# The memory layer's input normed and turned inside each group, with a path ring of seven buffers

## The diff under test

The loop over the groups goes. `layer3_input` becomes a third back layer: its steps are woven into the passes of front and back, right behind level 3's attention, and the last group's stand at the end of the pass with the back alone. It reads the state from `h_all` in place of a copy of it, and uses PSUM bank 3. `input_all` now lives through the whole program; the ring of path products has seven buffers in place of eight, and the wide weights are staged in another region while loading. The three strings that weave front and back are new.

```diff
--- before.py
+++ after.py
@@ -43,7 +43,7 @@
 BASE = TREE_DEPTH - 3
 RUNS = 2 ** BASE // RUN
 SUBSETS = ((4,), (4, 5), (4, 5, 6), (4, 6), (5,), (5, 6), (6,))
-CHUNK_RING = 8
+CHUNK_RING = 7
 WPIECE = 32
 HEADS = 8
 KEYS = 64
@@ -926,10 +926,11 @@
     loaded, wide_loaded, cleared, high, low, ready, own = (m.sem("weights_" + x) for x in (
         "packed", "wide", "constants", "high", "low", "differences", "dve"))
     columns = sum(split_columns().values())
-    stage_wide = m.shared[:, 0:columns]
+
+    stage_wide = m.room[:].rearrange("p k t -> p (k t)")[:, 3 * TOK:3 * TOK + columns]
     buffers = 4
     piece_loaded = [m.sem(f"tree_weights_loaded_{i}") for i in range(buffers)]
-    stage = m.shared[:, columns:columns + buffers * WPIECE * F].rearrange("p (k n f) -> p k n f", k=buffers, f=F)
+    stage = m.shared[:, 0:buffers * WPIECE * F].rearrange("p (k n f) -> p k n f", k=buffers, f=F)
     pieces = 2 ** (TREE_DEPTH + 1) // WPIECE
 
     def load_piece(queue, i, half):
@@ -1421,47 +1422,50 @@
 def layer3_input(nc, m, g):
 
     s = m.back_stream
-    norm = Norm(m, s, "l3i", s.h, s.n, s.nT, split=True)
+    state = m.h_all[:, bass.ts(g, GS * F)].rearrange("p (b f) -> p b f", b=GS)
+    norm = Norm(m, s, "l3i", state, s.n, s.nT, bank=3, split=True)
     own = m.sem("l3i_dve")
-    mine = m.input_all[:, bass.ts(g, TOK)]
-    with nc.Block() as block:
-        @block.tensor
-        def _(pe):
-            norm.pe_turn_twice(pe)
-
-        @block.scalar
-        def _(a):
-            norm.act_root(a)
-            a.wait_ge(norm.inps, 1)
-            a.copy(mine, m.ps[:, 0, :]).then_inc(norm.high, 1)
-
-        @block.vector
-        def _(v):
-            link = chain_of(v, own)
-            link(v.tensor_copy(s.h[:].rearrange("p b f -> p (b f)"), m.h_all[:, bass.ts(g, GS * F)]))
-            norm.dve_moments(v, link)
-            norm.dve_scale(v, link).then_inc(norm.normed, 1)
-            v.wait_ge(norm.high, 1)
-            low = m.input_all[F:128, bass.ts(g, TOK)]
-            v.tensor_tensor(low, m.ps[F:128, 0, :], low, ALU.subtract).then_inc(norm.low, 1)
-            v.wait_ge(norm.low, 1)
+
+    def tensor(pe):
+        yield 5
+        norm.pe_turn_twice(pe)
+
+    def scalar(a):
+        yield 2
+        norm.act_root(a)
+        yield 6.5
+        a.wait_ge(norm.inps, 1)
+        a.copy(m.input_all[:, bass.ts(g, TOK)], m.ps[:, 3, :]).then_inc(norm.high, 1)
+
+    def vector(v):
+        link = chain_of(v, own)
+        yield 0
+        norm.dve_moments(v, link)
+        yield 3.3
+        norm.dve_scale(v, link).then_inc(norm.normed, 1)
+        yield 8
+        v.wait_ge(norm.high, 1)
+        low = m.input_all[F:128, bass.ts(g, TOK)]
+        link(v.tensor_tensor(low, m.ps[F:128, 3, :], low, ALU.subtract))
+
+    return Programs(tensor, scalar, vector)
 
 
 
 ORDER = {
     "tensor":
-        "bbbbbbfbbbbbbbbbbfbfffbbbbfbfbbbbbfbbffbbbbbfbfbffbfbbffbffbfffbbbbfbfbfbbbfbfbbbbbbbfbbfbfbfbfbffbf"
-        "fffffffffffffffffffbbbbfbbbbbfbfffbfffffbfbbffbbbffbbffbbbbbbbbbbbbffbbbffbbbfffbfb",
+        "bbbfbbbbbbbbfbfffbbbbffbbfbffbbbfbbfbbffbbbfbbbffbffbffbfbbbbfbbfbfbbbfbfbbbbbbbbfbffbbbfbbfbffbffbf"
+        "fffbbbbbbbbbbbffbffffffffffffbbbfbbfbbfbbffffffffbbfbfbffbbbffbbbffbbbbffbbbfbfbbffb",
     "scalar":
-        "bbbbbbfbbbbbbbffbfbbfbbbfbbfffbbffffffffffffffbbfffffffffbbffbbbffbffbffbbfbbfbbbbfbfbbfbf",
+        "bbbbfbbbbfbbfbfbbfbbfbfffbfbbfbffbbbffffffffffffffbbfffbbbbbfbbfbbffbbfbfbbffbfffbfbffbfbfbb",
     "vector":
-        "bbfffbbbbfbbbbfbfbfbfbfbbbbffbbbfffbfbfbfbfbbbbbbbfbfbffbffbfbbbbfbbfbbffbfffbbbbffbfbffffffffffffff"
-        "bbffbffffffbffbbffbbffbbbbffbbbbbbfffbfffbffbf",
+        "bfbffbfbfbfbfbbffbbbbbffbbffbfbfbffbfbbbbbfbfbfbfbbbffbfbbbbfbbfbffbfbfbfbbfffbbbbbbbfbffbbfbffffffb"
+        "ffbbffbbffbbffffffbbffbffbffbbffbfffbffbfbfbfbbbf",
 }
 
 FRONT = ((0, layer0_tokens), (13.5, layer0_attention), (32, layer0_mixture), (57, layer1_attention), (76, layer1_mixture),
          (113, layer2_attention))
-BACK = ((0, layer2_tree), (98, layer3_attention))
+BACK = ((0, layer2_tree), (98, layer3_attention), (135, layer3_input))
 LAST = 1000
 
 
@@ -2120,6 +2124,7 @@
         m.dram = {"win": win, "table": table, "head": head}
         m.ps = ctx.enter_context(nc.psum_tensor("ps", [128, BANKS, 512], F32))
         m.h_all = sb(ctx, "h_all", [128, SEQS * F])
+        m.input_all = sb(ctx, "input_all", [128, SEQS * T], F16)
         m.back_stream = Stream(ctx, nc, "back")
         m.ident16 = sb(ctx, "ident16", [128, 128], F16)
         cols = pack_columns()
@@ -2189,7 +2194,6 @@
             sems.clear()
             with ExitStack() as phase:
                 sems_of = phase
-                m.input_all = sb(phase, "input_all", [128, SEQS * T], F16)
                 m.table = sb(phase, "table", [128, TABLES, CHUNKS * 2 * F])
                 m.front = sb(phase, "front", [128, 256])
                 m.scaled = sb(phase, "scaled", [128, 128])
@@ -2236,9 +2240,6 @@
                     def _(v):
                         v.memset(m.shift[:, 0:1], -SHIFT)
                         v.memset(m.shift[:, 1:2], SHIFT)
-                with nc.Fori(0, groups) as g:
-                    layer3_input(nc, m, g)
-                    nc.all_engine_barrier(sems_to_clear=used())
                 lay = Memory3(m, groups, heads)
                 first_front(nc, m, lay)
                 nc.all_engine_barrier(sems_to_clear=used())
```

## What the kernel has to compute

```python
h = _L0_tok_ref(x, ...)                                    # convolution, stride 2: 256 -> 128 tokens
h = h + _L0_attn_ref(_layernorm(h), ...)
h = h + _L0_ffn_ref(_layernorm(h), ...)                    # mixture of experts
h = h + _L1_attn_ref(_layernorm(h), ...)
h = h + _L1_ffn_ref(_layernorm(h), ...)                    # mixture of experts
h = h + _L2_attn_ref(_layernorm(h), ...)
h = h + _L2_ffn_ref(_layernorm(h), ...)                    # tree of depth 7, 255 nodes
h = h + _L3_attn_ref(_layernorm(h), ...)                   # 8 heads, no softmax, causal
h = h + _L3_ffn_ref(_layernorm(h), ...)                    # product-key memory, then attention

def _layernorm(x, axis=-1, eps=1e-05):
    m = jnp.mean(x, axis=axis, keepdims=True)
    v = jnp.var(x, axis=axis, keepdims=True)
    return (x - m) / jnp.sqrt(v + eps)
```

## Where the time went without the edit

| | us |
|---|---|
| median of 3 runs | 4474.49 |
| lowest, highest run | 4453.47, 4475.43 |
| the profiled execution | 4449.38 |
| its span | 4447.6 |
| TensorE (PE) busy | 4012.9 (90%) |
| VectorE (DVE) busy | 3169.0 (71%) |
| ScalarE (ACT) busy | 2189.7 (49%) |
| TensorE's granted clock, mean of the execution | 0.936 |

### One profiled run, no edit

How to read it: one execution, slowest core, us unless ns; L and a number is a source line. 1 busy time by engine, 2 the same in 40 slices (tenths; PEclk the granted TensorE clock), 3 DMA queues, 4 the chain that set the end, 5 groups by cost and what they waited for, 6 DMA issues and landing times. The chain is left out here.

```text
span 4447.6 us, 54233 instructions
## 1 busy us (share of the span) xinstructions
PE 4012.9 (90%) x18144; PEld 2224.1 (50%) x18144; DVE 3169.0 (71%) x8796; ACT 2189.7 (49%) x3717; POOL 127.7 (3%) x268
## 2 busy tenths in 40 slices
PE   0679879798897984799999999999999999999998
PEld 0455556555555553355555455555455554455554
DVE  5366766767576664677787787777777777777776
ACT  2234343543444421455655555555555555555654
POOL 0000000000000000000000000000000000000000
PEclk9979878898897987799999999999999999999999
DMA  4000000000000000000000000000000000000000
GB/s 115 0 7 7 1 7 1 7 1 7 7 1 7 1 7 3 26 22 5 24 5 4 24 5 5 23 5 3 24 5 5 23 4 5 24 4 5 24 5 12
DMA packets 23345, 51.79 MB, mean 12 GB/s; under 512 B 10880, under 2 KB 19328, under 8 KB 20608
## 3 DMA queue, kind: packets, MB, share of 16 engines
q1 hardware_dynamic: 22720, 45.87, 3.4%
q10 hardware_dynamic: 320, 2.10, 0.2%
HBM read 46.91 MB, written 1.05 MB: 11 GB/s over the span
## 5 line engine op out<-in xcount | busy, mean ns | idle before, releaser
L1629 PE MATMUL ps<-wts,table 128*128 128x512 f32 x4096 | 1929.7, 594 | 0.0
L1703 ACT ACTIVATE exps<-ps,shift 128x1024 f32<-128x1024 f32 x1024 | 1140.1, 1114 | 1085.2 <-PE ps L1615 1085.2
L1748 DVE SCALAR_TENSOR_TENSOR wts<-ps,exps 128x1024 f32<-128x1024 f32 x1024 | 1253.9, 1224 | 544.9 <-issue 192.5
L1629 PEld LDWEIGHTS ps<-wts,table 128*128 128x128 f32 x4096 | 781.1, 191 | 643.5 <-issue 493.7
L1615 PE MATMUL ps<-mixes,sel 128*128 128x512 f16 x2048 | 616.0, 383 | 27.1 <-issue 14.4
L1078 PE MATMUL ps<-path,tree_w 128*128 128x512 f16 x2040 | 484.4, 387 | 17.9 <-DVE path L1263 16.8
L1615 PEld LDWEIGHTS ps<-mixes,sel 128*128 128x128 f16 x2048 | 185.7, 100 | 354.7 <-issue 312.6
L1078 PEld LDWEIGHTS ps<-path,tree_w 128*128 128x128 f16 x2040 | 198.9, 100 | 252.1 <-issue 20.4
L1257 DVE TENSOR_TENSOR path<-path,turn 128x2048 f16<-128x2048 f16 x224 | 267.8, 1222 | 44.0 <-PE ps L1078 40.2
L614 DVE TENSOR_TENSOR room<-room,ps 128x512 f32<-128x512 f32 x96 | 66.1, 688 | 152.1 <-PE ps L503 152.0
L1725 POOL COPY x<-input_all 128x512 f16<-128x512 f16 x66 | 40.3, 611 | 3785.4 <-PE ps L1569 1793.8
(11 more groups left out here) (276 smaller groups left out, 4876.5 us busy)
## 6 DMA issues: line engine op xcount, KB each, us to landing
table<-table_dram SPq DMA_DIRECT2D x9, 2048.0 KB, 7.8
front<-head_dram SPq DMA_DIRECT2D x66, 128.0 KB, 2.1
path<-tree_w_dram SPq DMA_DIRECT2D x12, 512.0 KB, 6.9
room<-win_dram SPq DMA_DIRECT2D x9, 640.0 KB, 4.0
path<-tree_w_dram ACTq DMA_DIRECT2D x4, 512.0 KB, 19.7
path<-wide_dram SPq DMA_DIRECT2D x1, 1920.0 KB, 11.9
packed<-pack_dram SPq DMA_DIRECT2D x1, 1774.0 KB, 21.9
wo<-head_dram SPq DMA_DIRECT2D x64, 16.0 KB, 2.0
```

What stands on the lines that cost most here:

```text
L1629: pe.matmul(m.ps[:, 4 + u % 2, :], m.table[:, table, c * 128:(c + 1) * 128], m.wts[:, (u * CHUNKS + c) % RING, :], start=c == 0, stop=c == ...
L1703: a.activation(m.exps[:, at, :].rearrange("p k t -> p (k t)"), m.ps[:, at, :].rearrange("p k t -> p (k t)"), ACT.Exp, bias=m.shift[:, 0:1] ...
L1748: v.scalar_tensor_tensor(flat(m.wts[:, at, :]), flat(m.ps[:, sums, :]), 0.0, flat(m.exps[:, sums, :]), ALU.is_ge, ALU.mult).then_inc(s["we ...
```

## Forecast, written ahead of the run

TensorE was taken to set the pace in the shared passes, and the removed loop to lie wholly on the path. 64.0 less 6.3 less 21 gave a gain of 37 us: 4437 us, between 4400 and 4463.

## On the chip

Slower: a run takes 1.5% more time than it did.

The kernel became slower: 4531.24 us (4529.47 to 4535.39) against 4469.89 us of the kernel before, run beside it; the ratio is 1.015, with a 95% interval of 1.0124 to 1.0177 (ratios here and below are as on record; the quotient of these two medians is 1.0137). The profiled execution of the changed kernel spans 4527.6 us, 80.0 us more than that of before. In the page of after TensorE is busy 4085.2 us (4012.9 before) with the same 18144 matrix multiplications, and its mean granted clock is 0.923 (0.936 before).

The account below looks back on a forecast made before the run.

Parts of the forecast that it names:

- the loop that goes: Separate loop that norms and turns the eight groups, before the memory stage: 64.0 us wholly on the path, removed by the change.
- the last group's chain: In the last group, with no front beside it, the input layer's chain stays bare: 6.3 us come back.
- the new order of steps: In the shared passes: put at nothing, as it could go either way by some microseconds a pass.
- strongest way to the other side: New order and shorter ring leave TensorE waiting, 12 us more in each of seven shared passes: 4501 us; slower, chance 0.07.
- The input layer's cost in a pass: In seven shared passes, the chain partly covered by the front's last layer: 3 us a pass, 21 us.
- 16 turns: The input layer's work on TensorE in each shared pass: at least 2.0 us more, 14 us in all.
- The ring of seven: At the path products: VectorE's 27.3 us of waits over six passes are for the busiest engine; put at nothing.

## Looking back

### Why the prediction was wrong

The forecast was 4437 us, a gain of 37: 64.0 for the loop that goes, less 6.3 for the last group's chain and 3 in each of seven shared passes. Measured were 4531 against 4470, a loss of 61.

- **The main cause is the new order of steps.** The kernel before with nothing changed but the three strings that weave front and back took 4567.2 us against 4450.2, ratio 1.0229; a shared pass, in which the back layers of one group and the front layers of the next share the engines, grew from 191.9 to 208.2 us, of the 211.1 that it has with the whole change. Of these 16.3 us, 11.1 are TensorE busy longer with the same number of matrix multiplications, at a mean granted clock of 0.82 in place of 0.86, and 5.2 are idle time. Taken from the mean clock, some 10.6 us of a pass are the price of the longer time at the half level (an estimate).
- **The step that failed: the sum put nothing down for the new order of steps, "which could go either way by some microseconds a pass".** The order alone lengthened the profiled execution by 120.7 us (24.3 up to the first group's last write, 97.8 in the six passes behind it, 1.4 less after them), twice the 57.7 us that the removed loop could give. The prediction's own strongest way to the other side, 12 us more in each pass from the new order and the shorter ring and 4501 us, named the place; it was given too small a chance (0.07 for slower), and the passes grew by 19.2 us. It had TensorE waiting as the way in which they grow; that is 7.6 us of the 19.2, the other 11.6 are TensorE busy longer.
- **Putting the old order back doesn't save the change.** With the old order under the rest of the change (the input layer's steps at the ends of the passes) the kernel took 4509.7 us, ratio 1.0115 (1.0053 to 1.0178), which does not stand clear of the 1.015 of the change. There the ring of seven (7.4 us a pass by itself) and the chain of the input layer, with no other work beside it at the end of a pass (8.2), take the new order's place. The new order is the cause in the kernel as it was changed; with either order the change loses.
- **The loop's price was right.** The loop was taken to lie wholly on the path, and the last group's chain to stay bare. From the last write of the state to the memory stage it is 11.6 us in place of 68.5: 57.0 us gained where 57.7 were forecast.
- **The input layer's cost in a pass agrees with the forecast, with the order that was made for it.** From the new order alone to the whole change a pass grows by 2.9 us (3 forecast for the input layer; the shorter ring is in the 2.9), and the profiled span falls by 40.7 us (37 forecast). Passes within one of these executions lie up to 9 us apart (204.6 to 213.4 us, and 208.1 to 216.8), so an agreement this close is in part luck. Its 16 turns were put at 2.0 us at least, their time in the old loop, where the clock was at the half level (1.98 us at 0.50); in five of six passes they took 1.09 us, at the full one. Hung bare at the end of the old order it costs 8.2 us a pass beyond the ring's part.
- **The ring of seven: putting it at nothing was wrong with the old order; its own price in the changed kernel is not measured.** It was said that VectorE's waits for a free buffer are waits for the busiest engine, which a shorter ring doesn't slow. With the old order and the ring of seven alone the kernel took 4508.0 us against 4450.2: VectorE's waits at the products grew from 40.2 to 126.1 us over the execution, and the front's steps behind them on the same engine came late for TensorE (13.8 us in 8 waits at one step that had none before). In the changed kernel the waits put down to TensorE are 29.5 us, and another 28.6 us in seven waits at the same line are most likely for the ring too; with the new order and the ring of eight they are 10.2 us in all. So VectorE waits for the shorter ring there as well, but with the input layer together it costs a pass the 2.9 us above.
- **TensorE's time was taken as fixed work.** The sum counted added work and added waits; it had no term for the clock. With the ring of seven alone, two neighbouring passes with the same 979 matrix multiplications took 194.5 and 204.2 us, at 0.88 and 0.83. With the old order and VectorE 1.6 us later in each pass a pass grew by 9.5 us; 0.5 us later cost 0.43% of the time (0.15 to 0.72), about 19 us, where 0.5 us in each of eight passes would be 4. So a shift of the work by 1 to 3 us a pass, which was what the sum dealt in, can have a price several times its size here.
- **What the runs don't settle:** which steps of the new order lose the clock, and why it falls and rises where it does. With the first 60 us of the old order ahead of the rest of the new one, TensorE's idle time in a pass fell from 28.2 to 25.9 us, but a pass took 216.9 us, since the clock stayed at the half level longer still (0.77 over the passes). Part of the 16.3 us is then the favourable timing of the kernel before; with VectorE 1.6 us later in each pass under either order, the new one costs 12.0 us a pass. No run has the input layer in the passes with a ring of eight.

### What to carry to other kernels

A change that comes with a new order of steps is at least two changes: price the order by itself, on the old kernel, before the work that it was made for. Where TensorE's granted clock moves between its two levels inside a loop, a sum of works and waits is not enough: look at the clock of each pass, compare passes of one execution with the same work, and try a small delay to see whether the time follows it or jumps. And in an engine that takes its steps in order and serves two streams, a wait for the busiest engine need not be free, since the other stream's steps stand behind it.

### What the runs showed of the hardware

The granted clock did not follow from the order of the instructions alone. With the same first instructions of a pass, TensorE reached the full clock 4.3 us after it got busy in the kernel before; in the kernel before with the first 60 us of a pass in the old order and the rest in the new one, it was busy for 28.4 of 28.7 us at the half level. Passes of that kernel, each with the same work, ran from 199.8 to 229.9 us. In the fastest execution with VectorE 0.5 us later in the old order, passes of 187.0 us, shorter than any of the kernel before (191.1 to 194.7), took turns with passes of 195.3.
